# A decoder layer's decay product: the lower left block of the triangular matrix left out

## What was changed

The second chunk of the product (`c` is 1) has the matrix rows 128 to 255. In these rows the columns 0 to 127 are zero. The product of that chunk now reads and writes the columns 128 to 255 alone; the first chunk and the bias are as before.

```diff
                 for t in range(TG * g, TG * (g + 1)):
                     ps = PREP_PS[g][t % TG // 2][:, cols(t % 2, D)]
                     for c in range(KD):
-                        nc.tensor.matmul(ps, xT_sb[:, c, cols(t)], wsum[:, c, :], start=c == 0, stop=False)
+                        nc.tensor.matmul(ps[:, P * c:D], xT_sb[:, c, cols(t)], wsum[:, c, P * c:D], start=c == 0, stop=False)
                     for part in range(2):
                         mm = nc.tensor.matmul(ps, ones[:], bias_part[part][:], start=False, stop=part == 1)
```

## The computation

```python
mask = j >= i
Wr = jnp.where(mask, w0[:, None] * (dv0 ** e / DECAY_CONSTANT), 0.0)
Wc = jnp.where(mask, w1[None, :] * dv1 ** (e / DECAY_CONSTANT), 0.0)
out = jnp.einsum('bes,st->bet', x, Wr + Wc) + bias
...
x = _layernorm(x + attn(x))                  # the product above
x = _layernorm(x + q * running_sum(ctx*ctx)) # a decayed sum along the tokens
x = _layernorm(x + ffn(x))                   # 16-head attention, then 16 experts and a shared one
```

## The kernel as it stood

| what | value |
|---|---|
| time, median of three runs | 1078.97 us (1072.68 to 1082.55) |
| profiled execution, from first to last instruction | 1071.2 us |
| TensorE matmul busy | 1037.6 us (97%) |
| VectorE busy | 610.4 us (57%) |
| ScalarE busy | 416.6 us (39%) |
| line 297 (the product) in the chain that ended last | 2% of the span |
| line 299 (the bias) in the same chain | 1% of the span |
| mean granted TensorE clock | 0.993 |

### Profiler output for the unedited kernel

How to read it: one execution, slowest core, us unless ns; L and a number is a source line. 1 busy time by engine, 2 the same in 40 slices (tenths; PEclk the granted TensorE clock), 3 DMA queues, 4 the chain that set the end, 5 groups by cost and what they waited for, 6 DMA issues and landing times.

```text
span 1071.2 us, 16905 instructions
## 1 busy us (share of the span) xinstructions
PE 1037.6 (97%) x6320; PEld 885.0 (83%) x6320; DVE 610.4 (57%) x1741; ACT 416.6 (39%) x1060; POOL 164.5 (15%) x136
## 2 busy tenths in 40 slices
PE   5979999999999999999999999999999999999996
PEld 3669999999999999999998777777777777778875
DVE  6665656556565655656567765544545454545456
ACT  2477343343534334352465554322322242233233
POOL 0002112221221222122131200200210030012000
PEclk9989999999999999999999999999999999999998
DMA  8000000000000000000000200200020001000011
GB/s 302 20 11 20 21 10 21 20 20 10 20 20 10 20 20 20 10 10 1 2 1 1 87 1 1 87 1 1 1 86 0 0 17 68 0 0 1 1 40 39
DMA packets 10681, 27.22 MB, mean 25 GB/s; under 512 B 1297, under 2 KB 3730, under 8 KB 10002
## 3 DMA queue, kind: packets, MB, share of 16 engines
q1 hardware_dynamic: 10642, 26.70, 6.8%
HBM read 24.60 MB, written 2.10 MB: 25 GB/s over the span
## 4 chain that ended last, share of the span: by engine, by line
PE 91%; DVE 5%; ACT 2%; issue 1%; DMA 0%; POOL 0%; SPq 0%; DVEq 0%; ACTq 0%
PE bank L284 72%; PE bank L352 5%; PE bank L433 5%; PE bank L515 3%; PE bank L359 3%; PE bank L297 2%; DVE hh_lo L1115 1%; PE bank L299 1%; DVE stats L873 1%; DVE xs L1093 0%; DMA w_row<-in_aw 0%; DVE hT_lo L930 0%; DVE xs L916 0%; PE bank L316 0%; ACT prob L635 0%
## 5 line engine op out<-in xcount | busy, mean ns | idle before, releaser
L635 ACT ACTIVATE prob<-prob,nbias 128x128 f32<-128x128 f32 x256 | 99.7, 391 | 190.3 <-DVE nbias L979 190.2
L284 PE MATMUL bank<-hT_hi,wm_hi 128*128 128x512 f32 x400 | 158.9, 397 | 0.4 <-ACT silu L724 0.4
L284 PE MATMUL bank<-hT_hi,wm_lo 128*128 128x512 f32 x400 | 157.8, 394 | 0.0
L284 PE MATMUL bank<-hT_lo,wm_hi 128*128 128x512 f32 x400 | 157.4, 393 | 0.0
L1101 DVE TENSOR_TENSOR gated<-bank,silu 128x512 f32<-128x512 f32 x100 | 68.9, 689 | 122.3 <-PE bank L284 113.7
L737 ACT ACTIVATE hh_hi<-hid 128x512 fp32r<-128x512 f32 x88 | 55.6, 632 | 210.8 <-DVE hid L1111 210.8
L789 POOL TENSOR_TENSOR prob<-prob,rinv 128x512 f32<-128x512 f32 x64 | 66.6, 1041 | 383.1 <-DVE rinv L991 383.1
L284 PE MATMUL bank<-wm_hi,hh_hi 128*128 128x256 f32 x400 | 121.9, 305 | 2.0 <-DVE hh_lo L1115 1.9
L284 PE MATMUL bank<-wm_lo,hh_hi 128*128 128x256 f32 x400 | 112.8, 282 | 0.0
L284 PE MATMUL bank<-wm_hi,hh_lo 128*128 128x256 f32 x400 | 112.7, 282 | 0.0
L284 PE MATMUL bank<-hT_hi,w_qk_hi 128*128 128x512 f32 x256 | 111.2, 434 | 0.0
(11 more groups left out here) (142 smaller groups left out, 2233.6 us busy)
## 6 DMA issues: line engine op xcount, KB each, us to landing
raw_m<-in_w_moe SPq DMA_DIRECT2D x5, 2240.0 KB, 8.3
raw_qk<-in_w_att SPq DMA_DIRECT2D x16, 256.0 KB, 3.0
ctx_sb<-in_ctxT SPq DMA_DIRECT2D x4, 512.0 KB, 8.4
xT_sb<-in_xT SPq DMA_DIRECT2D x4, 512.0 KB, 8.9
raw_v<-in_w_att SPq DMA_DIRECT2D x8, 256.0 KB, 3.0
raw_o<-in_w_att SPq DMA_DIRECT2D x8, 256.0 KB, 3.0
out_x<-xn SPq DMA_DIRECT2D x3, 512.0 KB, 2.9
out_x<-xn SPq DMA_DIRECT2D x2, 256.0 KB, 2.2
```

Of the source, the lines that this page charges most:

```text
L284: mm = nc.tensor.matmul(out_ap, stat(a), mov(b), start=first and n == 0, stop=last and n == total - 1, **kw)
L635: ins = nc.scalar.activation(prob[:, b, :], prob[:, b, :], ACT.Exp, bias=nbias[:, b:b + 1], scale=SCALE, accum_out=rowsum[:, b:b + 1])
```

## Expected

VectorE was taken to wait for TensorE's decay product until the second half of group 2; eight slow tiles save 4.0 us, making that start some 3.8 us earlier: 1078.97 - 3.8 = 1075.2 us, range 1068 to 1081.

## Measured

Change in run time: -0.49%.

The changed kernel took 1069.76 us in the median (1069.09 to 1075.92, 19 executions), the kernel before 1078.38 us on the same occasions (1072.68 to 1082.55, 19 executions). The ratio is 0.9951, with a 95% interval from 0.9932 to 0.9971: about 5.3 us less, 3.1 to 7.3.

A forecast was written before the change was run, and what follows sets the result against it.

The forecast's parts named there:

- the size of a tile's saving: In TensorE's decay product, halving the columns of two of a tile's four records saves 0.5 us slow, 0.27 us fast.
- the time of the fast level: TensorE's fast level still comes near 36.5 us, so about one more tile of group 2 is done at the slow level.
- the wait that decides: VectorE waits for TensorE's product at 43.17 us, the second half of group 2; that start comes some 3.8 us earlier.
- Its strongest way to the other side: No fast level before the product ends: tiles of 2.23 us, group 3 over 2 us late for VectorE, 1081 us.

## Afterwards

### Why the prediction was right, and which steps missed

The prediction was 1075 us, 3.8 us less than before, from a product that TensorE runs 0.5 us a tile faster while VectorE waits for it. The direction and the stage were right. The kernel took 1069.76 us, and the comparison of all executions gives 5.3 us less (ratio 0.9951, 0.9932 to 0.9971). Three of its steps missed: the size of a tile's saving, the time of the fast level, and the wait that decides.

In what follows the sixteen token tiles are numbered in groups of four, 0 to 3. The turned running sums are eight transposes that TensorE does between groups 1 and 2. TensorE has two levels: a tile of the product takes 2.73 us at the slow and 1.49 us at the fast one with the full block, 2.30 and 1.28 us without it. Where a profile records a fall of the clock, the slow tiles stand beside a granted clock of 0.50, which is 1.2 of 2.4 GHz.

**The main cause.** The product's tiles run at TensorE's slow level, VectorE's moments (the mean and variance for its layer norm) wait for them, and each tile has lost 0.43 us, from 2.73 to 2.30 us. What the change brings in an execution is this figure times the slow tiles that are waited for:

- The executions of both kernels lie in three groups by their time. Over all 82 of the kernel before and 31 of the changed one that were timed, the groups have their middles at 1073.2, 1078.5 and 1082.3 us before (33, 34 and 15 executions) and at 1069.6, 1072.4 and 1075.7 us after (17, 4 and 10).
- The shortest groups differ by 3.6 us. In them the eight tiles of groups 0 and 1 count, 8 x 0.43 = 3.4 us. With the block left out in those eight tiles alone, seven of twelve executions lay between 1069.4 and 1070.25 us; with it left out in the other eight alone, the shortest group stayed at 1073.05 us. Left out in groups 0 and 1 alone, the block takes 3.4 to 3.6 us off each of the three groups of executions.
- The longest groups differ by 6.6 us. In them all sixteen tiles are slow and VectorE waits for all four groups, 16 x 0.43 = 6.9 us. A profile of the changed kernel in this group shows all sixteen tiles at 2.30 us; a profile with the block left out only in groups 2 and 3 shows sixteen slow tiles too, and its executions lie half way, at 1079.0 us.
- With each difference weighted by the share of the group before, (33 x 3.6 + 34 x 6.1 + 15 x 6.6) / 82 gives 5.2 us, near the measured 5.3.

That the level is what makes the columns dear was shown by raising it: with products on a constant tile ahead of the decay product the first eight tiles ran at 1.49 us with the full block and at 1.28 us without it, in one profile each, and the shortest executions of both took 1065.9 us. There the change gained nothing that shows. In the two profiled executions, in which groups 2 and 3 ran slow after that start, it gained 2.4 us (1074.34 against 1071.99).

**The saving of a tile.** It was put at 0.5 us slow and 0.27 fast, from eight transposes of 128 columns in 1.97 and eight short products in 1.06 us. It measured 0.43 and 0.21. Of the 2.30 us, 0.72 are the bias and 1.00 the two records of 256 columns, which leaves 0.29 us for each of the two halved ones, where 0.25 had been assumed. The saving is 14% less, and 3.4 us for eight tiles instead of 4.0.

**When the fast level comes.** The prediction let it come near 36.5 us and took that as given. In the profile of the kernel before it came shortly before 38.4 us: the first tile of group 2 is slow up to its last record, which starts there and takes 0.28 us instead of 0.41. In that of the changed kernel it came by 34.4 us, behind the turned running sums as before, and moved forward with them; VectorE could start on the second half of group 2 4.64 us earlier, not 3.8. And the prediction had no eye for the executions in which the level doesn't come during the product. Its strongest way to the other side, that the thinner stream keeps TensorE slow to the end of the product and costs 2 us, describes ten of the 31 executions of the changed kernel, by the one of them that was profiled. But the kernel before has such executions as well, and against them the change gains most. The Trainium skill, "TensorE: Matmul & The Clock Gate", section "What's actually happening", says that the number of slow products of one kernel varies from run to run; two profiles of the changed kernel agree, with nine slow tiles and with sixteen.

**The wait that decides.** The forecast took VectorE's start on the second half of group 2 for what the rest follows. In the shortest executions it isn't. Of the 4.64 us by which that start moved, 0.8 didn't reach VectorE's start on group 3. A multiply of VectorE on eight columns took 1.04 us instead of 0.17 and ended 0.03 us behind a subtraction of GpSimd. In three other profiles of short executions (two of the kernel before, one with the block left out in groups 0 and 1 alone) a small operation of VectorE ends 0.02 or 0.03 us behind the same subtraction, at 44.66, 44.66 and 41.37 us. In the second profile of the kernel before, VectorE's start came 0.55 us earlier than in the first, and the span was no shorter, 1071.4 against 1071.2 us.

The subtraction hangs on ScalarE's work for group 1, which the eight tiles of groups 0 and 1 move. From the start of the first product to the end of the subtraction it is 32.05 us in both profiles of the kernel before, 28.64 us in that of the changed kernel, and 28.63 us with the block left out in groups 0 and 1 alone: 3.4 us less, 8 x 0.43. That would be why these tiles nearly alone set the gain there, and why the saving of groups 2 and 3 all but vanished. So it is partly luck that the forecast of 3.8 us lies near the 3.6 us of the shortest executions. The Trainium skill, "GPSIMD Engine Reference", section "Specifications", says that GpSimd and VectorE share their way into SBUF and collide when VectorE's instruction has two inputs there or runs in a two-port mode; the 1.04 us multiply has two such inputs, which agrees. The small operation that ends with the subtraction in the other three profiles has one input, and no run shows whether it ran in a two-port mode. No run took the subtraction away, so that it holds VectorE rests on the coinciding times.

**The size.** A gain of 3.8 us from a median of 1078.97 gave 1075.2. The median of before was of the middle group, the one of after of the shortest, so the medians differ by 8.6 us, and the interval of the ratio is the better measure.

Left open: the middle groups of executions have no profile, so the tiles that are slow in them weren't counted (their 6.1 us would be fourteen tiles of 0.43, where twelve to thirteen had been expected); and why the turned sums bring the fast level in some executions and not in others wasn't tried. The shares of the groups scatter too much to say whether the change shifts them (12 of 19 and then 5 of 12 executions of the changed kernel in the shortest group).

### What to carry to other kernels

Price a removed piece of TensorE work at the level at which its stage really runs, read from the durations of equal records, and multiply by the pieces that somebody waits for: here eight tiles of 0.43 us in the best executions and sixteen in the worst, and nothing that showed in the best ones once the same stage started at the fast level. Where executions fall into groups, compare group with group; a median jumps between them and told 8.6 us where the like executions differ by 3.6 to 6.6. And follow the time gained to the next thing that VectorE may be held by: a short VectorE operation that lasts until a GpSimd one ends, here 1.04 us instead of 0.17, may have taken some of it.

### What the hardware showed that was not expected

The fp32 product, with its bias products of one row, kept TensorE at work without a gap for 18.4 us (after) and 21.8 us (before) up to the turned sums, and didn't bring the fast level by itself in the profiles. Where the level came during the product, it was within 4 us of the start of the turned running sums, and in two profiles (all sixteen tiles slow) it didn't come then either. After a start at the fast level, brought by products on a constant tile, an idle time of 1.98 or 4.31 us ahead of the turned sums was followed by the slow level for all of groups 2 and 3.

The granted clock of the profile doesn't tell of the slow level at the start. Its table by stretch (start and end, length, then busy time and instructions of TensorE, weight loads, VectorE, ScalarE and GpSimd, granted clock, DMA share, GB/s) shows full speed, 1.00, for the changed kernel, in an execution in which every tile ran slow, at 2.30 us:

```profile
30.00:36.00 6.00, 6.00 (x21) 4.75 (x21) 4.70 (x21) 0.41 (x2) 0.00 (x0) 1.00 0.00 0
```

The same kernel with the products ahead of it, again with tiles of 2.30 us, but after the level had been up and had fallen, stands at 0.50, the lower of the two levels (1.2 of 2.4 GHz):

```profile
28.00:48.00 20.00, 20.00 (x60) 15.20 (x58) 11.07 (x48) 7.49 (x17) 2.48 (x2) 0.50 0.08 27
```

The durations of equal records, 1.65 us against 0.92 for the four of a tile, are what can be relied on here.
